# Gathers one block ahead, waits for the first owner and the SiLU table moved, the last two expert blocks' second product in fp32

## The chip, the cores and the metric

The kernel runs on one core of one Trainium2 chip. The metric is the device time of one execution in microseconds (us), as the median of several runs. TensorE (PE in the profile) multiplies matrices, VectorE (DVE), ScalarE (ACT) and GpSimd (POOL) do the elementwise work, SyncE (SP) issues most transfers, and GpSimd issues those that go through a list of rows.

## The reference

```python
x = L0_attn_hidden_states                                   # (8, 256, 256) float32
x = x + _L0_attn_ref(_layernorm(x), wq, wk, wv, wo, ...)    # 32 heads of 64, 8 key heads, rotary, causal softmax
x = x + _L0_ffn_ref(_layernorm(x), gate, w0, w1, wo)        # 8 experts of width 512, the best 2 of each token

# _L0_ffn_ref
gate_logits = jnp.einsum('bsd,de->bse', x, gate_kernel)
top_k_weights, top_k_indices = jax.lax.top_k(gate_logits, 2)
top_k_weights = jax.nn.softmax(top_k_weights)
...
h0 = jnp.einsum('bsd,edm->bsem', x, w0_kernel)
h1 = jnp.einsum('bsd,edm->bsem', x, w1_kernel)
inter = jax.nn.silu(h0) * h1
out = jnp.einsum('bse,bsem,emd->bsd', combine, inter, wo_kernel)
```

## The kernel before

**Attention.** There are 8 batches of 256 tokens and 8 key heads, so 64 turns `(b, g)`; the code writes out by hand what each engine does in each turn. In a turn TensorE makes the scores of four heads, transposes earlier probabilities, projects the queries of the turn two ahead (`next_q`), adds earlier heads into the output and does one other thing (`other_projection`: values, keys, or a step of the routing). VectorE works through four slots, one for each head: the row maxima (`maxima`), the reciprocals of the sums (`inverses`), and between them the rotary products of the coming queries (`rope_q`, tiles `by_cos` and `by_sin`, after slot 2). GpSimd adds these products (`rotated`) and divides the exponentials. TensorE can overwrite the projection bank only when `by_sin` is done. In the last two batches the free slots of VectorE also hold the routing of tokens to experts, by `routing_last(g, slot)` for batch 7: there `row_moments` and `row_newton` compute the normalisation of batch 6's rows, and turn `(7, 2)` is the one in which they stand.

**Experts.** The tokens are sorted by expert into 39 blocks of 128 rows (`BLOCKS`); the first 17 (`EARLY_BLOCKS`) hold only tokens of the first six batches. For block `j`: GpSimd gathers its rows from DRAM into one of three buffers (`gather(j)`, tile `xs`, `RING` = 3); TensorE transposes them (`tx`), ScalarE and VectorE split the transpose into a high and a low part (`x_copy`, `x_lo`), TensorE makes `h0` and `h1` (`hidden`, six matmuls of 512 columns each), ScalarE applies SiLU, VectorE multiplies (`gate_rows`, tile `raw`), TensorE transposes the product (`g_transposes`, `tg`) and multiplies it with the second weights (`output`, `yb`), VectorE weighs the result (`y_scale`, `y`), and GpSimd adds it to the output in DRAM (`scatter(j)`). Each scatter waits until the one before it has landed. GpSimd's loop is `gather(j + 3)`, then `scatter(j)`. Which expert owns a block is read by TensorE's sequencer from the tile `owners` into a register (`owner(j)`), from which it works out the weights' addresses (`first_addresses`).

Up to block 14 the second product is a plain fp32 product (L1694). From block 15 on (`THREE_FROM`) it is made of three products of high and low parts (L1711): ScalarE copies the expert's second weights (`second_split_hi`), VectorE makes their low part (`second_split_lo`, L1878) and that of the product (`g_lo`, L1871).

The weights of the eight experts come into SBUF at the end of the attention and during the first expert blocks; they too are split into parts, the last half of each in the block before it is needed (L1559).

## Time and profile before

| | us |
|---|---|
| runs | 795.3, 797.04, 797.36 |
| median | 797.04 |
| profiled execution, its own time | 795.58 |
| span of its trace (first to last instruction) | 793.8 |
| TensorE busy | 747.8 (94% of the span) |
| VectorE, ScalarE, GpSimd busy | 560.9, 505.5, 428.3 |

The profiled execution's own time is 1.78 us longer than the span of its trace. Times inside the trace count from the first instruction. In rows of a timeline, the brackets at the end say how long the engine had been idle and who released it. TensorE is busy for nearly the whole span, so the rows to look for are those in which it waits, and those at the end, where there is nothing left to overlap with.

### The profile page before, as it was taken

Reading aid. Unit: us, or ns where it says so; the run is one execution under the profiler, and the core shown is the slowest. Engines: PE = TensorE matmul, PEld = TensorE weight load, DVE = VectorE, ACT = ScalarE, POOL = GpSimd, SP = SyncE. Lnnn points to the kernel's source line nnn. Section 1 sums busy time; section 2 is a strip of 40 time slices with the busy share of each in tenths; the row PEclk is TensorE's granted clock in tenths of the full one; section 3 lists DMA queues with packets and bytes.
Section 4 is the critical chain, followed back from the end, with each engine's and each line's share of the span. In section 5 each row is a group of like instructions: output and inputs, shape, how many; then the busy total and the mean of one; then the engine's idle time right before and its main releaser. Section 6 shows DMA issues by size and latency. Waiting matters only on the chain.

```text
span 793.8 us, 19659 instructions
## 1 busy us (share of the span) xinstructions
PE 747.8 (94%) x6080; PEld 640.4 (81%) x6080; DVE 560.9 (71%) x2166; ACT 505.5 (64%) x1562; POOL 428.3 (54%) x673
## 2 busy tenths in 40 slices
PE   5799999999999999999999999999799999999993
PEld 5678888888888888888888888877577777888883
DVE  6887677667666757766775785888756656777772
ACT  2678877776776777677777667768554433555551
POOL 1466665656656556465565546555424544566552
PEclk9899999999999999999999999999999999999997
DMA  8343031212211211221221212123973232222330
GB/s 251 97 125 117 29 89 48 68 41 68 74 35 55 61 62 47 63 67 39 71 68 35 61 41 68 41 67 109 374 266 51 43 53 41 50 42 48 55 54 5
DMA packets 52854, 61.07 MB, mean 77 GB/s; under 512 B 10544, under 2 KB 45616, under 8 KB 52752
## 3 DMA queue, kind: packets, MB, share of 16 engines
q1 hardware_dynamic: 44816, 50.07, 20.6%
q0 software_dynamic: 7488, 9.36, 7.0%
q8 instruction: 51, 0.84, 0.5%
q10 hardware_dynamic: 448, 0.39, 0.3%
q14 instruction: 51, 0.42, 0.2%
HBM read 26.21 MB, written 9.32 MB: 45 GB/s over the span
## 4 chain that ended last, share of the span: by engine, by line
PE 72%; DVE 13%; issue 5%; DMA 4%; ACT 4%; POOL 1%; SPq 1%; POOLq 0%; DVEq 0%; ACTq 0%
PE h L1669 12%; PE attn_out L541 10%; PE projected L387 9%; PE probsT L501 9%; PE scores L488 8%; PE heads_out L520 5%; PE yb L1711 4%; PE projected L408 3%; PE heads_out L523 2%; PE yb L1694 2%; PE projected L365 2%; PE tg L1682 2%; DMA xs<-xn_rows,from_token 2%; DVE masked L759 1%; DVE masked L761 1%
## 5 line engine op out<-in xcount | busy, mean ns | idle before, releaser
L1011 POOL TENSOR_SCALAR probs<-exps,inv_sums 128x128 f32<-128x128 f32 x256 | 96.5, 377 | 215.2 <-DVE inv_sums L767 165.0
L626 ACT COPY pT<-probsT 128x384 f32<-128x384 f32 x256 | 121.7, 475 | 79.2 <-PE probsT L501 79.1
L617 ACT ACTIVATE exps<-masked,neg_max 128x128 f32<-128x128 f32 x256 | 103.1, 403 | 57.8 <-DVE neg_max L761 57.4
L501 PE MATMUL probsT<-identity,probs 128*128 128x128 f32 x768 | 130.2, 279 | 5.3 <-ACT pT L626 5.2
L619 ACT ACTIVATE exps<-masked,neg_max 128x256 f32<-128x256 f32 x256 | 127.3, 497 | 0.0
L1012 POOL TENSOR_SCALAR probs<-exps,inv_sums 128x256 f32<-128x256 f32 x256 | 124.7, 487 | 0.0
L1972 POOL DMA_INDIRECT out<-y,to_token x39 | 69.3, 1777 | 94.7 <-DVE y L1888 48.9
L387 PE MATMUL projected<-xT_hi,w 128*128 128x256 f32 x488 | 106.4, 298 | 2.5 <-DVE k_sin L749 1.6
L1669 PE MATMUL h<-experts_w,xsT_hi 128*128 x312 | 104.6, 416 | 4.0 <-DVE experts_w L1559 2.0
L488 PE MATMUL scores<-kT,qT 64*128 64x128 f32 (+1 forms) x1024 | 103.1, 340 | 5.6 <-DMA qT<-rotated 4.1
L761 DVE CUSTOM_DVE_ANT_0 masked<-scores,tables 128x256 f32<-128x256 f32 x256 | 107.5, 420 | 0.2 <-issue 0.2
L759 DVE CUSTOM_DVE_ANT_0 masked<-scores,tables 128x128 f32<-128x128 f32 x256 | 71.9, 281 | 46.1 <-PE scores L488 38.7
L501 PEld LDWEIGHTS probsT<-identity,probs 128*128 128x128 f32 x768 | 87.8, 142 | 19.2 <-issue 10.9
L997 POOL TENSOR_TENSOR rotated<-by_cos,by_sin 128x512 f32<-128x512 f32 x63 | 83.4, 1324 | 19.9 <-DVE by_sin L738 19.9
L488 PEld LDWEIGHTS scores<-kT,qT 64*128 64x128 f32 x1024 | 73.3, 189 | 20.0 <-issue 10.5
L767 DVE RECIPROCAL inv_sums<-sums 128x2 f32<-128x2 f32 x256 | 41.7, 163 | 66.5 <-ACT exps L619 64.9
L387 PEld LDWEIGHTS projected<-xT_hi,w 128*128 128x128 f32 x488 | 80.3, 192 | 5.5 <-DVE k_sin L749 3.0
L520 PE MATMUL heads_out<-pT,v_all 128*64 128x256 f32 x512 | 80.3, 392 | 0.6 <-ACT pT L626 0.6
L387 PE MATMUL projected<-xT_lo,w 128*128 128x256 f32 x244 | 69.2, 284 | 0.0
L1669 PEld LDWEIGHTS h<-experts_w,xsT_hi 128*128 128x128 f32 x312 | 53.4, 189 | 13.7 <-issue 6.4
L772 DVE TENSOR_TENSOR oT_lo<-heads_out,oT_hi 128x512 fp32r<-128x512 f32 x64 | 44.0, 687 | 25.8 <-ACT oT_hi L631 25.7
L1669 PE MATMUL h<-experts_w,xsT_lo 128*128 x156 | 61.5, 394 | 0.0
(208 smaller groups left out, 1683.1 us busy)
## 6 DMA issues: line engine op xcount, KB each, us to landing
qT<-rotated SPq DMA_DIRECT2D x254, 64.0 KB, 2.2
experts_w<-w_in SPq DMA_DIRECT2D x16, 512.0 KB, 7.6
kT<-k_cos SPq DMA_DIRECT2D x62, 128.0 KB, 3.4
raw<-w_attn SPq DMA_DIRECT2D x20, 256.0 KB, 3.0
experts_w_out<-w_out SPq DMA_DIRECT2D x8, 512.0 KB, 9.1
out<-x_all SPq DMA_DIRECT2D x8, 256.0 KB, 2.4
xn_rows<-raw SPq DMA_DIRECT2D x8, 256.0 KB, 2.7
x_all<-x SPq DMA_DIRECT2D x1, 1792.0 KB, 11.2
```

The lines of the kernel that those rows point to most:

```text
L387: mm = nc.tensor.matmul(bank[:, a * SEQ:(a + 1) * SEQ], part[:, at:at + P], x[:, b % 2, k, :], start=(i % 6 == 0), stop=(i % 6 == 5))
L488: mm = nc.tensor.matmul(s_bank[2 * pair + odd][:, tt * SEQ:tt * SEQ + (tt + 1) * P], qT[rows, g % 2, pair, tt * P:(tt + 1) * P], kT[rows, ...
L501: mm = nc.tensor.transpose(p_bank[:, at:at + P], probs[:, h, at:at + P], ident[:, :])
L520: mm = nc.tensor.matmul(o_bank[rows, pair * SEQ:(pair + 1) * SEQ], v, pT[:, n % 2, h, 0:2 * P], start=(pair == 0), stop=False, skip_group_ ...
L617: nc.scalar.activation(exps[:, h, 0:P], masked[:, h, 0:P], ACT.Exp, bias=neg_max[:, h, 0:1], scale=-1.0, accum_out=sums[:, h, 0:1])
L619: nc.scalar.activation(exps[:, h, P:3 * P], masked[:, h, P:3 * P], ACT.Exp, bias=neg_max[:, h, 1:2], scale=-1.0, accum_out=sums[:, h, 1:2] ...
L626: nc.scalar.copy(pT[:, n % 2, h, :], p_bank[:, 0:3 * P]).then_inc(pT_done, 1)
L761: nc.vector.tensor_tensor_reduce(masked[:, h, P:3 * P], s_bank[h][:, SEQ:2 * SEQ], mask[:, 0:2 * P], -(HD ** -0.5), 3e38, ALU.add, ALU.min ...
L997: nc.gpsimd.tensor_tensor(rotated[:, m % 2, :, :], by_cos[:, :, :], by_sin[:, :, :], ALU.add).then_inc(q_rotated, 1)
L1011: nc.gpsimd.tensor_scalar(probs[:, h, 0:P], exps[:, h, 0:P], inv_sums[:, h, 0:1], 1.0, ALU.mult, ALU.mult)
L1012: nc.gpsimd.tensor_scalar(probs[:, h, P:3 * P], exps[:, h, P:3 * P], inv_sums[:, h, 1:2], 1.0, ALU.mult, ALU.mult).then_inc(probs_done, 1)
L1669: mm = nc.tensor.matmul(ps[:, :], x[:, j % RING, k * P:(k + 1) * P], first_weights(expert, part, which * KT + k), start=(n == 0), stop=(n ...
```

## The change

Five things change, and nothing else in the program.

1. GpSimd issues each gather one block sooner: `gather(3)` ahead of the loop, then `gather(j + 4)` before `scatter(j)`.
2. At the start of the experts TensorE reads the first owner and works out its addresses between the transposes of block 0 and the last output product of the attention, no longer behind that product. The dummy SiLU that loads ScalarE's table goes from the end of the last attention turn to behind the last `out_hi`. In block 0 the split of block 1's rows (`x_copy(1)`, `x_lo(1)`) goes ahead of block 0's SiLU and gating, and `hidden(j)` waits for the SiLU of block `j - 1` where it waited for its gating.
3. In batch 7 `row_moments` goes from slot 2 to slot 3 of turn 2, behind the rotary products, and the first Newton step from there to slot 0 of turn 3.
4. Blocks 37 and 38 make their second product in fp32, with no split of the second weights or of the gated rows; their transposes go to two tiles in `raw` in place of `gT`.
5. Block 38 does its second half of work in halves of 256 columns (`last_block_ends`): `h1`, gating, transposes, copies and the second product, each half in a PSUM bank of its own. `output(37)` stands between `h0` and `h1` of block 38, and the transposes of block 37 ahead of `h0`.

```diff
-            if (b, g) == (LAST, 7):
-                nc.scalar.activation(r["sums"][:, 0, 0:1], r["sums"][:, 0, 0:1], SILU)
...
         out_hi(LAST, KV_HEADS - 1)
+        nc.scalar.activation(r["sums"][:, 0, 0:1], r["sums"][:, 0, 0:1], SILU)
...
-            if (g, slot) == (2, 2):
+            if (g, slot) == (2, 3):
                 rt["row_moments"](dve, LAST - 1)
-            if (g, slot) == (2, 3):
+            if (g, slot) == (3, 0):
                 rt["row_newton"](dve, 0, 1)
...
+        def last_block_ends(expert):
+            for half in range(2):
+                n = 0
+                for k in range(KT):
+                    for x, part in ((xT_hi, 0), (xT_hi, 1), (xT_lo, 0)):
+                        at = expert * 2 * WI + part * WI + (KT + k) * MLP + half * MLP // 2
+                        mm = nc.tensor.matmul(last_h1[half][:, 0:MLP // 2], x[:, LAST % RING, k * P:(k + 1) * P],
+                                              w[:, bass.ds(at, MLP // 2)], start=(n == 0), stop=(n == 3 * KT - 1))
+                        n += 1
+                mm.then_inc(h1_ps, 1)
+            pe.wait_ge(gT_done, LAST)
+            for half in range(2):
+                pe.wait_ge(gated_done, LAST + 1 + half)
+                for k in range(MT // 2):
+                    at = half * MLP // 2 + k * P
+                    mm = nc.tensor.transpose(last_tg[half][:, k * P:(k + 1) * P], gated[:, at:at + P], ident[:, :])
+                mm.then_inc(gT_ps, 1)
+            for half in range(2):
+                pe.wait_ge(gT_done, LAST + 1 + half)
+                for k in range(half * MT // 2, (half + 1) * MT // 2):
+                    mm = nc.tensor.matmul(last_yb[:, 0:EMB], gT_of(LAST)[:, k * P:(k + 1) * P], ...)
+            mm.then_inc(yb_ps, 1)
...
         x_transposes(0)
+        slots_ready(0)
+        expert = owner(0)
+        for n in range(4):
+            first_addresses(expert, n)
         attention_output()
         pe.wait_ge(xT_lo_done, 1)
-        expert = owner(0)
-        slots_ready(0)
...
-            pe.wait_ge(gated_done, j)
+            pe.wait_ge(silu_done, j)
...
+        last, expert = expert, following
+        g_transposes(LAST - 1)
+        pe.wait_ge(xT_lo_done, LAST + 1)
+        slots_ready(LAST)
+        hidden(LAST, expert, 0, nothing)
+        output(LAST - 1, last)
+        last_block_ends(expert)
...
         rt["row_newton"](dve, 0, 1)
+        x_lo(1)
         gate_rows(0)
-        x_lo(1)
...
         pool.wait_ge(r["out_started"], 16 * (BATCH - 1))
+        gather(RING)
         for j in range(BLOCKS):
-            if j + RING == EARLY_BLOCKS:
+            ahead = j + RING + 1
+            if ahead == EARLY_BLOCKS:
                 rt["gathers_ready"](pool, 1)
-            if j + RING < BLOCKS:
-                gather(j + RING)
+            if ahead < BLOCKS:
+                gather(ahead)
             scatter(j)
```

On TensorE at the start of the experts, the rows before are these: the end of the attention's last output product (`attn_out`), the read of the owner and the first matmuls of block 0. `ISA` is a register instruction of the sequencer, here one of the address computations.

```order
L541 MATMUL attn_out<-w_last,oT_lo 128x256
L541 MATMUL attn_out<-w_last,oT_hi 128x256
L1727 TENSOR_LOAD owners [waits xsT_lo_done]
L1727 ISA x2
L1669 ISA [waits slot_split]
L1669 MATMUL h<-experts_w,xsT_hi 128x512
L1669 ISA
L1669 MATMUL h<-experts_w,xsT_hi 128x512
L1669 MATMUL h<-experts_w,xsT_lo 128x512
```

The same engine after the change, from block 0's transposes on:

```order
L1667 MATMUL tx<-identity,xs 128x128 [waits xs_in0]
L1667 MATMUL tx<-identity,xs 128x128
L1765 TENSOR_LOAD owners [waits slot_split]
L1765 ISA x2
L1676 ISA x4
L1676 REGISTER_ALU
L541 MATMUL attn_out<-w_last,oT_hi 128x256 [waits o_lo_done]
L541 MATMUL attn_out<-w_last,oT_lo 128x256
```

One read of the owner, six register instructions and one register addition stand between the transposes and the output product; behind that product nothing stands ahead of the first matmul of `h`.

On VectorE in turn `(7, 2)` the rows before run from the maxima of slot 2 (L759, L761) to the rotary products; L1298 to L1303 are `row_moments`.

```order
L761 ISA masked,neg_max<-scores,tables 128x256
L761 ISA neg_max 128x1
L1298 BN_AGGR moments<-stats 128x2 x2
L1301 TENSOR_SCALAR newton<-moments 128x2 [waits route_step]
L1302 TENSOR_SCALAR newton<-newton 128x2 [waits route_step]
L1303 TENSOR_SCALAR newton<-newton 128x2 [waits route_step]
L767 RECIPROCAL inv_sums<-sums 128x2 [waits exp_done,route_step]
L737 TENSOR_TENSOR by_cos<-projected,tables 128x512 [waits q_rotated,q_ps]
L738 TENSOR_TENSOR by_sin<-projected,tables 128x512
```

And after the change, from the same place:

```order
L766 RECIPROCAL inv_sums<-sums 128x2 [waits exp_done]
L736 TENSOR_TENSOR by_cos<-projected,tables 128x512 [waits q_rotated,q_ps]
L737 TENSOR_TENSOR by_sin<-projected,tables 128x512
L758 ISA masked,neg_max<-scores,tables 128x128 [waits s_ps,exp_done]
L758 ISA neg_max 128x1
L760 ISA masked,neg_max<-scores,tables 128x256
L760 ISA neg_max 128x1
L1297 BN_AGGR moments<-stats 128x2 x2
L1300 TENSOR_SCALAR newton<-moments 128x2 [waits route_step]
L1301 TENSOR_SCALAR newton<-newton 128x2 [waits route_step]
L1302 TENSOR_SCALAR newton<-newton 128x2 [waits route_step]
```

The products come directly behind the reciprocal, and the moments stand where the products of this turn have just been handed to GpSimd.

At the end, VectorE had these rows before, from the low part of the second weights for block 37 to the last weighing:

```order
L1878 TENSOR_TENSOR second_lo<-experts_w_out,second_hi 128x1024 [waits second_hi_done]
L1871 TENSOR_TENSOR gT_lo<-tg,gT_hi 128x512 [waits gT_done]
L1853 TENSOR_TENSOR raw<-h,raw 128x512 [waits gT_ps,h1_ps,silu_done]
L1888 TENSOR_SCALAR y<-yb,row_weight 128x256 [waits y_out1,yb_ps,weight_done]
L1875 TENSOR_LOAD owners
L1875 ISA x2
L1876 ISA
L1878 TENSOR_TENSOR second_lo<-experts_w_out,second_hi 128x1024 [waits second_hi_done]
L1871 TENSOR_TENSOR gT_lo<-tg,gT_hi 128x512 [waits gT_done]
L1888 TENSOR_SCALAR y<-yb,row_weight 128x256 [waits y_out2,yb_ps,weight_done]
```

After the change these stand there, from the weighing of block 36 on:

```order
L1947 TENSOR_SCALAR y<-yb,row_weight 128x256 [waits y_out0,yb_ps,weight_done]
L1947 TENSOR_SCALAR y<-yb,row_weight 128x256 [waits y_out1,yb_ps,weight_done]
L1912 TENSOR_TENSOR raw<-h,raw 128x256 [waits h1_ps,gT_ps,silu_done]
L1912 TENSOR_TENSOR raw<-pairs,raw 128x256 [waits h1_ps]
L1947 TENSOR_SCALAR y<-ranks,row_weight 128x256 [waits y_out2,yb_ps,weight_done]
```

Both splits of the second weights and both low parts are gone, and the last gating stands behind the weighing of block 37 in two halves.

## Rows read from the trace of the kernel before

**Rows 1.** The page: chain of work that ended last, by engine.
```profile
PE 72%; DVE 13%; issue 5%; DMA 4%; ACT 4%; POOL 1%; SPq 1%; POOLq 0%; DVEq 0%; ACTq 0%
```

**Rows 2.** Timeline of TensorE, start of the experts: start us, us, instruction, idle before.
```profile
571.39 0.20 PEld L1653 LDWEIGHTS tx<-identity,xs 128*128 128x128 f32 x2 [1.41 <-DMA xs<-xn_rows,from_token]
571.39 0.44 PE L1653 MATMUL tx<-identity,xs 128*128 128x128 f32 x2 [1.16 <-DMA xs<-xn_rows,from_token]
571.63 0.39 PE L541 MATMUL attn_out<-w_last,oT_hi 128*128 128x256 f32 x1
...
573.96 0.72 PE L1669 MATMUL h<-experts_w,xsT_hi 128*128 x2 [0.62 <-issue]
...
578.64 0.73 PE L1669 MATMUL h<-experts_w,xsT_hi 128*128 x2 [1.41 <-DVE xsT_lo L1865]
```

**Rows 3.** Timeline of VectorE, same stretch: add of the output, low part of block 1.
```profile
573.37 0.69 DVE L779 TENSOR_TENSOR x_all<-x_all,attn_out 128x512 f32<-128x512 f32 x1 [0.44 <-PE attn_out L541]
...
576.17 0.16 DVE L1310 SCALAR_TENSOR_TENSOR newton<-newton 128x2 f32<-128x2 f32 x1
...
578.06 0.42 DVE L1865 TENSOR_TENSOR xsT_lo<-tx,xsT_hi 128x256 fp32r<-128x256 f32 x1
```

**Rows 4.** TensorE's sequencer by line: owner (571 to 576 us), addresses; ns min/median/max.
```profile
L1727 PEldq TENSOR_LOAD <-owners x2: 311/402/493, 573.0 to 575.0; - x2
...
L1662 PEldq FUSED_REGOPS  x5: 60/79/88, 579.8 to 580.6; - x5
```

**Rows 5.** Tile xs: who waited for it (us, times); then TensorE's timeline at block 19.
```profile
  PEld tx L1653: 4.3, 6
  PE tx L1653: 1.9, 3
...
678.82 0.44 PE L1653 MATMUL tx<-identity,xs 128*128 128x128 f32 x2 [0.41 <-DMA xs<-xn_rows,from_token]
```

**Rows 6.** Line 1301 (ns min/median/max), then timelines of turns (7, 2) to (7, 4).
```profile
L1301 DVE TENSOR_SCALAR newton<-moments x8: 168/169/995, 124.5 to 575.2; 128x2 f32<-128x2 f32 x8
...
530.96 0.29 DVE L759 CUSTOM_DVE_ANT_0 masked<-scores,tables 128x128 f32<-128x128 f32 x1 [1.44 <-PE scores L488]
...
519.94 0.51 PE L1216 MATMUL projected<-both,squares 128*128 128x96 bf16 x12 [1.53 <-DVE by_sin L738]
...
527.84 0.39 PE L408 MATMUL projected<-w,xT_hi 128*128 128x256 f32 x1
```

**Rows 7.** Chain of work: transposes, one `h`, three-part product, fp32 product; start, us.
```profile
682.10 0.44 PE tg L1682 x4
682.53 1.40 PE h L1669 x6
...
684.15 1.43 PE yb L1711 x12
...
651.89 1.73 PE yb L1694 x8
```

**Rows 8.** Timelines of the end; then landing times of the last three scatters (tile y).
```profile
774.07 0.65 PE L1669 MATMUL h<-experts_w,xsT_hi 128*128 x2
...
781.90 0.71 PE L1711 MATMUL yb<-second_hi,gT_hi 128*128 128x256 f32 x4 [2.44 <-DVE second_lo L1878]
...
784.29 0.48 DVE L1888 TENSOR_SCALAR y<-yb,row_weight 128x256 f32<-128x256 f32 x1 [1.89 <-PE yb L1711]
...
776.09 1.93 POOL L1972 DMA_INDIRECT out<-y,to_token  x1 [2.96 <-DMA out<-y,to_token]
780.90 2.32 POOL L1972 DMA_INDIRECT out<-y,to_token  x1 [2.88 <-DVE y L1888]
785.55 1.55 POOL L1972 DMA_INDIRECT out<-y,to_token  x1 [2.33 <-DVE y L1888]
...
DMA to landing us min/median/max: 2.7/3.1/3.5
```

**Rows 9.** Windows at the end: us, busy time of each engine, granted clock, DMA.
```profile
783.00:784.30 1.30, 1.11 (x6) 0.81 (x4) 0.01 (x1) 0.00 (x0) 0.23 (x1) 0.50 0.05 1
```

More of the change, by code:

```diff
@@ L1635, in experts, with in_parts, gT_of, half_columns @@
     LAST = BLOCKS - 1
+    gT_ends = {LAST - 1: r["raw"][:, 0, :], LAST: r["raw"][:, 1, :]}
+    last_yb = r["rank_bank"]
+    last_h1, last_tg = (h1, r["pair_bank"]), (tg, tx)
+    def in_parts(j):
+        return THREE_FROM <= j < LAST - 1
+    def gT_of(j):
+        return gT_ends.get(j, gT)
+    def half_columns(half):
+        return slice(half * MLP // 2, (half + 1) * MLP // 2)
     def split_half(j):
@@ L1693, in output, with output_parts @@
             for k in range(MT):
-                mm = nc.tensor.matmul(yb[:, 0:EMB], gT[:, k * P:(k + 1) * P], w_out[:, bass.ds(expert * WO + k * EMB, EMB)],
+                mm = nc.tensor.matmul(yb[:, 0:EMB], gT_of(j)[:, k * P:(k + 1) * P], w_out[:, bass.ds(expert * WO + k * EMB, EMB)],
                                       start=(k == 0), stop=(k == MT - 1))
             mm.then_inc(yb_ps, 1)
-        def output_parts(j, between=None):
+        def output_parts(j):
             i = j - THREE_FROM
@@ L1707, in output_parts @@
                     pe.wait_ge(gT_lo_done, i + 1)
-                    if between:
-                        between()
                 for k in range(MT):
@@ L1713, in output_parts @@
                     n += 1
+            mm.then_inc(yb_ps, 1)
[19 more added lines that the diff above has]
+                for k in range(half * MT // 2, (half + 1) * MT // 2):
+                    mm = nc.tensor.matmul(last_yb[:, 0:EMB], gT_of(LAST)[:, k * P:(k + 1) * P],
+                                          w_out[:, bass.ds(expert * WO + k * EMB, EMB)],
+                                          start=(k == 0), stop=(k == MT - 1))
             mm.then_inc(yb_ps, 1)
@@ L1741, in tensor @@
         following = owner(1)
-        for j in range(1, BLOCKS):
+        for j in range(1, LAST):
             last, expert = expert, following
@@ L1762, in tensor @@
             hidden(j, expert, 1, next_addresses)
-            if j < LAST:
-                x_transposes(j + 1)
+            x_transposes(j + 1)
             outputs_ready(j - 1)
-            if j < LAST:
-                output(j - 1, last)
+            output(j - 1, last)
             if j == EARLY_BLOCKS - 1:
@@ L1778, in tensor @@
                 rt["pairs"](pe, 1)
-        def last_transposes():
-            g_transposes(LAST)
-        output_parts(LAST - 1, last_transposes)
-        output(LAST, expert)
+        last, expert = expert, following
[5 more added lines that the diff above has]
+        last_block_ends(expert)
     def scalar(act):
@@ L1802, in g_copy, with g_copy_half @@
                 return
-            nc.scalar.copy(gT, tg[:, :]).then_inc(gT_done, 1)
+            nc.scalar.copy(gT_of(j), tg[:, :]).then_inc(gT_done, 1)
+        def g_copy_half(half):
+            act.wait_ge(gT_ps, LAST + 1 + half)
+            nc.scalar.copy(gT_of(LAST)[:, half_columns(half)], last_tg[half][:, 0:MLP // 2]).then_inc(gT_done, 1)
         def second_split_hi(j):
@@ L1830, in scalar @@
         x_copy(0)
-        for j in range(BLOCKS):
+        for j in range(LAST):
             if j == 2:
@@ L1835, in scalar @@
                 act.wait_ge(gated_done, j)
+            if j == 0:
+                x_copy(1)
             silu(j)
@@ L1838, in scalar @@
                 g_copy(j - 1)
-            if j < LAST:
                 x_copy(j + 1)
-            if j >= THREE_FROM:
+            if in_parts(j):
                 second_split_hi(j)
             side_work(j)
-        g_copy(LAST)
+        g_copy(LAST - 1)
+        act.wait_ge(gated_done, LAST)
+        silu(LAST)
+        g_copy_half(0)
+        g_copy_half(1)
     def vector(dve, attention_add):
@@ L1853, in gate_rows, with gate_last_rows @@
             nc.vector.tensor_tensor(gated, h1[:, :], act_h, ALU.mult).then_inc(gated_done, 1)
+        def gate_last_rows():
+            dve.wait_ge(silu_done, LAST + 1)
+            dve.wait_ge(gT_ps, LAST)
+            for half in range(2):
+                dve.wait_ge(h1_ps, LAST + 1 + half)
+                cols = half_columns(half)
+                nc.vector.tensor_tensor(gated[:, cols], last_h1[half][:, 0:MLP // 2], act_h[:, cols], ALU.mult).then_inc(gated_done, 1)
         def x_lo(j):
@@ L1887, in y_scale @@
             dve.sem_inc(passed, 1)
-            nc.vector.tensor_scalar(y[:, j % RING, :], yb[:, 0:EMB], weight[:, j % RING:j % RING + 1], None,
+            nc.vector.tensor_scalar(y[:, j % RING, :], (last_yb if j == LAST else yb)[:, 0:EMB], weight[:, j % RING:j % RING + 1], None,
                                     ALU.mult).then_inc(y_done, 1)
@@ L1944, in vector @@
         for j in range(BLOCKS):
-            if j >= THREE_FROM:
+            if in_parts(j):
                 second_split_lo(j)
                 g_lo(j)
-            if j < LAST:
+            if j < LAST - 1:
                 gate_rows(j + 1)
-                if j < LAST - 1:
-                    x_lo(j + 2)
+                x_lo(j + 2)
             side_work(j)
             y_scale(j)
+            if j == LAST - 1:
+                gate_last_rows()
     def gpsimd(pool):
```

8 lines of the change are left out of this document (4 added, 4 removed).

## The prediction

> **What bounds the kernel now.** The page first: the chain of work that ended last is TensorE for 72% and VectorE for 13% [rows 1]. An edit gains what it takes out of TensorE's waits, or from the tail, where nothing overlaps. So I went through TensorE's timeline for the rows in which it waits. There are four places that the change touches. At the start of the experts TensorE stands still for 0.62 us for the owner's register work, and for 1.41 us until block 1's low part is there [rows 2]. Six times the transposes of a block wait for its gather [rows 5]. In turn (7, 2) TensorE waits 1.53 us for `by_sin` [rows 6]. At the end it idles 2.44 us, waits for the split weights of block 38, and then weighing and scatter follow in series [rows 8]. Between them the expert blocks run with TensorE full.
>
> **Start of the experts: +0.3 of a possible 2.0 us.** Before, the output product starts at 571.63, directly behind the transposes of block 0, the owner is read at its end, and `h` starts at 573.96 [rows 2]. The owner's read starts at 573.0 [rows 4], so read, checks and one address take 0.96 us. After, all of this stands between the transposes (dispatched at 571.4, when the gather has landed) and the output product, with four more register instructions; each takes 0.06 to 0.09 us [rows 4] and, with the gap behind it, I take 0.14. The read itself may take 0.31 in place of 0.49 [rows 4]. So the product starts at about 571.5 + 0.96 - 0.18 + 4 x 0.14 = 572.85, some 1.2 us later than before. Taking 1.42 us (12 matmuls), it lets `h` of block 0 start at 574.3, 0.3 later than before: what was hidden behind the product is now ahead of it.
>
> VectorE pays too. Its add of the output waits for that product; from its start at 573.37 to the end of the first Newton step at 576.33 it has 2.96 us to do [rows 3], and in the new order `x_lo(1)` comes behind this. Add at 574.6, Newton to 577.55, the weights' choice and the low part (0.42) to 578.15, and `h` of block 1 at 578.3, where it stood at 578.64. The gating that stood ahead is out of the way, but the row work that now comes later takes most of the gain. If the sequencer hid the owner's work, `h` of block 1 could start 1.41 + 0.62 = 2.0 us sooner; if each step came out at the dear end (0.49 for the read, 0.19 each for the addresses), 0.1 later than before. I take 0.3. The moved SiLU takes ScalarE out of the last turn, but what follows there waits for the first gather at 571.39 anyway; in its new place it is covered by the same wait, and uncovered it would cost about the time of a table load before `x_copy(0)`. The wait of `hidden(j)` for SiLU in place of gating matters only here: elsewhere the gating is done well before.
>
> **Gathers: 1.8 us.** A late gather is one that lands after TensorE has finished `h`. Six times the weight loads waited, 4.3 us in all, and three times the matmuls, 1.9 us [rows 5]; the first of each, 1.41 and 1.16 [rows 2], is the very first gather, which stays where it is. So between 0.75 and 2.9 us is left, at blocks 6, 7, 11, 17 and 19. I take the middle, 1.8: at block 19 the wait is booked as 0.41 [rows 5], but the transposes started 0.81 us after the last matmul of `h`, where 0.23 is usual, since matmuls overlap. One block is about 5 us, more than any of these delays. The gather's wait (transposes and low part of the block whose buffer it takes) is over before GpSimd comes to it, as these stand ahead of `y` in VectorE's order. Behind the waiting gather on GpSimd is only the scatter, and it waits for its `y` anyway. `gather(17)` now waits for the late pairs just before the scatter of block 13; these are done 1 us before that block's `y`, so it costs nothing, and at most the 1 us of its issue.
>
> **Turn (7, 2): +0.35 of 1.5 us.** `by_sin` can be 1.6 us sooner without the moments ahead of it, so TensorE's wait of 1.53 goes [rows 6]. But VectorE has no idle time from there to 529, so its order only changes what is late next: the values' projection of turn (7, 3), which before started at 527.84, right as `by_sin` of that turn ended [rows 6]. VectorE has to do the same work before that point. What it can save is a stall: L1301 takes 0.17 and once took 0.99 [rows 6], in this very turn, while GpSimd was adding two tiles. In the new place GpSimd has just been handed the rotary products to add, so it may be caught again; the Newton step, a slot later, will not be. I take 0.35, with 0 and 1.5 as bounds; a gain that passes 527.84 is kept, since at 530.96 VectorE waits 1.44 us for TensorE [rows 6].
>
> What the Trainium skill says of it: by its page "SBUF — State Buffer" (section "Who interferes with whom"), a VectorE instruction in a two-port mode or with two SBUF inputs, and a GpSimd instruction that reads SBUF, shut each other out, and the one that starts later waits for the whole of the other. By that rule the moments go to the worst place, behind a GpSimd add, and this term would be nearer 0 than 1.5; the 0.99 above agrees with it.
>
> **The end: 1.9 us.** Before, `h` of block 38 starts at 774.07 and the last `y` at 784.29 [rows 8]. After, from the same 774.07: transposes 0.44, `h0` 1.40, product of block 37 in fp32 1.73 (0.3 dearer than 1.43 in parts) [rows 7], both halves of `h1` 1.43 (12 matmuls of 256 columns, as in the three-part product): 779.07. Then the second half's gating (0.15 + 0.42, a 128x256 operation of VectorE [rows 3]), its transposes to 780.0 and its copy to 780.45; the product of the first half (half of 1.73) fills that gap to 780.75, the second half follows to 781.65, and `y` starts at 781.8: 2.5 us sooner. No split weights are waited for.
>
> But the last scatter waits for the one before to land, and they come one behind the other: 776.09, 780.90, 785.55, landing after 3.1, 3.5 and 2.7 us [rows 8]; from landing to the next issue I take 0.87, as between the scatters of the blocks before. The scatter of block 36 stays at 776.09 and lands at 779.2. That of block 37 then goes at 780.05 and not 780.90. With its 3.5 us the last one goes at 784.4, a gain of 1.15. With the issue time of the last (1.55 against 2.32 and 1.93 [rows 8], which ran beside VectorE's low parts of the weights, now gone), both get 0.4 to 0.8 shorter and the last goes at about 783.3, a gain of 2.2. The `y` would be ready for 783.1. I take 1.9. What comes behind the last landing (785.55 + 2.7 = 788.3, 5.5 us ahead of the end of the span) is not touched.
>
> **Sum.** 0.3 + 1.8 + 0.35 + 1.9 = 4.35 us, against the profiled execution: 795.58 - 4.35 = 791.2. That execution lies 1.46 under the median of the runs shown; against the median the forecast is 797.04 - 4.35 = **792.7 us**. A measurement of this kernel can hardly tell less than 0.3% (2.4 us) from no change: its own three runs lie 0.26% apart.
>
> **The rivals.**
> - *The owner's work is hidden after all* and block 1 starts 2.0 us sooner, or the relief of turn (7, 2) carries through with 1.5: 1.2 to 2.9 us more, about 790.7. For it: elsewhere the sequencer runs ahead of the matmuls. Against: here it must pass the wait for the gather first. Chance 0.2.
> - *The scatters bind.* GpSimd's chain of scatters, one waiting for the landing of the other, goes at about 4.9 us a block from block 24 on, as TensorE does. If it can't go faster, blocks 17 and 19 give nothing back (0.8 of the 1.8) and the last scatter leaves with 0.5 gained: 0.3 + 1.0 + 0.35 + 0.5 = 2.15, 794.9. For it: most scatters waited for a landing, not for `y`. Against: after late ones it went at 4.65. Chance 0.17.
> - *The change doesn't do what it says*: the gathers were late for the transfer's own sake (those at blocks 7 and 19 took 4.0 us to land), and the start comes out even. Then only about 1.9 of the end is left, 795.1. Chance 0.05.
> - *Slower: TensorE's clock falls.* At the end it was granted 0.50, that is 1.2 of 2.4 GHz, behind the idle 2.44 us [rows 8, 9]. The new start adds 1.2 us of idleness to a stretch in which TensorE already waits for heads and gather. If the clock fell there and stayed down for d us, the blocks would cost d/2 more: it decides from d = 8.7 on, and at 14 us the time is 797.04 - 4.35 + 7 = 799.7. Against it: the stretch before, with waits of 1.16 and 1.41 us, ran at full clock. Chance 0.05.
>
> By its page "TensorE: Matmul & The Clock Gate" (Part 1) the Trainium skill has the array's rate follow how busy it has lately been; the fall behind the idle time agrees, and one more short pause would by that page change nothing.
>
> **How the numbers follow.** The sum as forecast has 0.53, with 791.3 to 794.2 as its own range. The range that is to hold 8 in 10 reaches to the hidden owner and the binding scatters: 789.6 to 795.3. Faster by over 0.3% means under 794.65: the forecast nearly whole (0.5), the first rival (0.2) and a third of the second and third (0.07), 0.77. Within 0.3%: 0.17. Slower: 0.06, the clock and something that I don't see.
>
> **What would show it.** Right: `attn_out` of the last batch starts some 1.4 us behind the first transposes, and `h` of block 1 waits for `xsT_lo` by under a microsecond; no `tx` waits for a gather but block 0's; `ranks` in turn (7, 2) no longer waits for `by_sin`, while the values' projection of (7, 3) does; no `second_lo` for block 37 and 38, last `y` about 2.5 us sooner against `h` of block 38, last scatter released by a landing. Wrong: an owner's read that overlaps, transposes that wait for gathers still, a last scatter that is released by `y`, a granted clock under 1.00 before the last microseconds.

## The result and the profile after

The changed kernel takes 794.06 us (median of 13 runs), the kernel before 797.03 in the runs beside it: ratio 0.9961, 95% interval 0.9952 to 0.9971, or 3.1 us less (2.3 to 3.8). The forecast was 4.35 us less. Of its four terms the turn and the end came out at their size, the gathers gave less on the mean of the traces, and the start of the experts, which was to give 0.3, cost 0.3 to 1.5.

The page of the changed kernel, chain of work that ended last, where [rows 1] had 72% and 13%:

```profile
PE 76%; DVE 13%; issue 4%; ACT 4%; DMA 1%; SPq 0%; POOL 0%; POOLq 0%; DVEq 0%; ACTq 0%
```

TensorE's share has grown although the kernel is shorter, as waits went away. That matmuls also took longer such a share can't show: two later kernels without that loss (`owner_first`, `lo_ahead`) have the same line on their pages. TensorE's timeline at the start of the experts shows it (start us, us, instruction, idle before):

```profile
572.70 0.44 PE L1667 MATMUL tx<-identity,xs 128*128 128x128 f32 x2 [1.63 <-DMA xs<-xn_rows,from_token]
574.20 0.55 PE L541 MATMUL attn_out<-w_last,oT_hi 128*128 128x256 f32 x1 [1.07 <-issue]
...
576.90 1.05 PE L1683 MATMUL h<-experts_w,xsT_hi 128*128 x2
...
581.44 0.63 PE L1683 MATMUL h<-experts_w,xsT_hi 128*128 x2
```

The output product starts 1.50 us behind the transposes (forecast 1.45). Then it takes 2.70 us to `h` of block 0 where 1.42 was reckoned, and a pair of `h` matmuls 1.05 where [rows 2] had 0.72. The windows say why. First the changed kernel, then the kernel before over the second stretch (us, busy time of PE, PEld, DVE, ACT, POOL, granted clock, DMA share, GB/s):

```profile
572.00:574.20 2.20, 0.44 (x3) 0.23 (x3) 0.90 (x4) 1.53 (x3) 0.00 (x0) 0.81 1.03 403
574.20:579.80 5.60, 5.60 (x21) 4.91 (x21) 2.45 (x11) 0.00 (x0) 0.95 (x1) 0.50 1.03 403
```

```profile
574.20:579.80 5.60, 4.19 (x19) 2.94 (x19) 3.87 (x20) 2.75 (x4) 0.46 (x1) 1.00 1.03 405
```

The granted clock is 0.50, that is 1.2 of 2.4 GHz, for the whole 5.6 us in which the output product and the first `h` run; by windows of 0.2 us it was there for 6.8 us, from 573.4 to 580.2. It fell behind 1.63 us of waiting for the gather and 1.07 us for the owner's register work, with only two transposes between them.

Turn (7, 2), timelines of TensorE, VectorE and GpSimd. TensorE's wait of 1.53 us for `by_sin` [rows 6] is gone; what it waits for now is `by_sin` of the next turn:

```profile
529.09 0.39 PE L408 MATMUL projected<-w,xT_hi 128*128 128x256 f32 x1 [0.58 <-DVE by_sin L737]
```

```profile
520.46 1.24 DVE L1300 TENSOR_SCALAR newton<-moments 128x2 f32<-128x2 f32 x1
```

```profile
520.40 1.27 POOL L996 TENSOR_TENSOR rotated<-by_cos,by_sin 128x512 f32<-128x512 f32 x1
```

The tile `xs`: who waited for it (us, times). [rows 5] had six waits of the weight loads and three of the matmuls; now the first gather alone is left:

```profile
  PEld tx L1667: 1.9, 1
  PE tx L1667: 1.6, 1
```

The end, timelines of TensorE, VectorE and GpSimd (against [rows 8]), and a window over the last matmuls, for the clock (against [rows 9]):

```profile
775.26 0.71 PE L1683 MATMUL h<-experts_w,xsT_hi 128*128 x2
...
776.74 1.89 PE L1708 MATMUL yb<-experts_w_out,raw 128*128 x8
...
781.00 1.99 PE L1749 MATMUL ranks<-experts_w_out,raw 128*128 x8
```

```profile
783.16 0.48 DVE L1947 TENSOR_SCALAR y<-ranks,row_weight 128x256 f32<-128x256 f32 x1 [2.66 <-PE ranks L1749]
```

```profile
776.99 1.55 POOL L2032 DMA_INDIRECT out<-y,to_token  x1 [3.04 <-DMA out<-y,to_token]
780.52 1.55 POOL L2032 DMA_INDIRECT out<-y,to_token  x1 [1.99 <-DMA out<-y,to_token]
784.43 1.55 POOL L2032 DMA_INDIRECT out<-y,to_token  x1 [2.35 <-DVE y L1947]
```

```profile
782.00:785.00 3.00, 0.98 (x5) 0.53 (x3) 0.48 (x1) 0.00 (x0) 0.65 (x2) 1.00 0.02 0
```

The clock no longer falls before the last matmul: the idle 2.44 us in which TensorE waited for split weights are gone.

**How the two traces stand to each other.** The first turns of the attention, the same code in both, ended 1.60 us later in the trace of after, and that is chance: in the twelve further traces that offset lies between -0.06 and +4.1 us. So I compare stretches, not times from the start. Four of them hold all that the change touches: turns (7, 2) and (7, 3); from the first transpose of block 0 to the first matmul of block 1; from `h` of block 5 to `h` of block 20; from `h` of block 37 to the end of the last weighing.

| us, by trace | turns (7, 2), (7, 3) | transposes 0 to block 1 | blocks 5 to 20 | block 37 to last `y` |
|---|---|---|---|---|
| before | 18.54 | 7.25 | 84.75 | 15.61 |
| after | 18.21 | 8.74 | 82.82 | 13.65 |
| gain | 0.33 | -1.49 | 1.93 | 1.96 |

### The profile page after: what moved, and what is told of

The parts are those of the page before. It is cut to its first block, busy times and chain, and to the rows that moved or that the text cites. A ratio compares the mean times of both kernels' runs of the same rounds, so it can differ in the third digit from the quotient of the medians.

```text
span 792.7 us, 19641 instructions
## 1 busy us (share of the span) xinstructions
PE 750.6 (95%) x6078; PEld 643.7 (81%) x6078; DVE 557.8 (70%) x2163; ACT 503.9 (64%) x1561; POOL 426.7 (54%) x673
## 4 chain that ended last, share of the span: by engine, by line
PE 76%; DVE 13%; issue 4%; ACT 4%; DMA 1%; SPq 0%; POOL 0%; POOLq 0%; DVEq 0%; ACTq 0%
PE h L1683 14%; PE attn_out L541 10%; PE projected L387 9%; PE probsT L501 9%; PE scores L488 9%; PE heads_out L520 6%; PE yb L1723 4%; PE yb L1708 3%; PE projected L408 3%; PE heads_out L523 2%; PE projected L365 2%; PE tg L1696 2%; DVE masked L758 1%; DVE masked L760 1%; ACT exps L619 1%
```

## The experiments

Twelve runs; each ratio is to the kernel before, run on the same chip. This table gives what decides about the start, from TensorE's timeline (idle time ahead of block 0's transposes; gap between them and the product; product to first matmul of block 1), with the granted clock from 574.20 to 579.80, the same window in every trace.

| kernel | idle | gap | clock | product to block 1 | transposes to block 1 |
|---|---|---|---|---|---|
| before | 1.16 | 0 | 1.00 | 7.01 | 7.25 |
| after | 1.63 | 1.07 | 0.50 | 7.24 | 8.74 |
| `again` | 1.93 | 1.07 | 0.70 | 6.27 | 7.78 |
| `moments_back` | 1.57 | 1.07 | 0.70 | 6.07 | 7.58 |
| `silu_back` | 2.31 | 1.07 | 0.73 | 6.07 | 7.58 |
| `start_only` | 1.80 | 1.06 | 0.70 | 6.42 | 7.92 |
| `before_owner` | 2.08 | 1.06 | 0.70 | 7.44 | 8.94 |
| `fillers` | 0 | 1.08 | 1.00 | 5.54 | 7.05 |
| `short_gap` | 1.73 | 0.42 | 1.00 | 5.57 | 6.43 |
| `owner_behind` | 1.54 | 0 | 1.00 | 5.56 | 5.76 |
| `owner_first` | 1.71 | 0 | 1.00 | 5.55 | 5.75 |
| `lo_ahead` | 1.66 | 0 | 1.00 | 4.95 | 5.15 |

By windows of 0.2 us the clock was at 0.50 for 6.8 us in the trace of the changed kernel and for 3.4 us in each of the five others in which it fell. It was at 1.00 from 560 to 590 us in the other eight traces, those of `gathers_only` and `end_only` included; these two have the start of the kernel before, and take 7.24 and 7.25 us from the transposes to block 1.

### `owner_behind`: the owner's work behind the product again

```diff
         x_transposes(0)
-        slots_ready(0)
-        expert = owner(0)
-        for n in range(4):
-            first_addresses(expert, n)
         attention_output()
         pe.wait_ge(xT_lo_done, 1)
+        expert = owner(0)
+        slots_ready(0)
```

> The changed kernel, but TensorE reads the first owner and works out its addresses behind the last output product again, as before. Theory A (the owner's work ahead of the product left TensorE idle for a further 1.07 us, its clock fell to half from 574.2 to 579.8, and that ate the start's gain): the product follows the transposes within 0.25 us, takes 1.42 and not 2.5 us, the granted clock stays at 1.00 up to 600, and the first matmul of block 1 comes at about 578.6 in place of 581.44 of the changed kernel's trace; 2.3 to 2.9 us faster than the changed kernel, about 791.5, a ratio of 0.993 to the kernel before. Rival B (the clock falls anyway, because the heads now end earlier and TensorE idles 1.6 us for the first gather): half clock from 573 on, at most 1 us better than the changed kernel, 793 to 794. Rival C (the start of block 1 is bound by VectorE's row work alone, and the clock costs nothing beside it): block 1 starts where it does in the changed kernel, 794.

Measured: 792.33 us, ratio 0.9946 (0.9928 to 0.9964). Its timeline of TensorE, and its clock:

```profile
570.94 0.44 PE L1667 MATMUL tx<-identity,xs 128*128 128x128 f32 x2 [1.54 <-DMA xs<-xn_rows,from_token]
571.14 0.36 PE L541 MATMUL attn_out<-w_last,oT_hi 128*128 128x256 f32 x1
...
573.57 0.73 PE L1683 MATMUL h<-experts_w,xsT_hi 128*128 x2 [0.75 <-issue]
...
576.70 0.73 PE L1683 MATMUL h<-experts_w,xsT_hi 128*128 x2
```

```profile
574.20:579.80 5.60, 5.60 (x28) 4.23 (x27) 4.17 (x21) 3.83 (x6) 0.99 (x2) 1.00 1.02 405
```

The clock stays up, and block 1 starts 5.76 us behind the transposes, 3.0 us sooner than in the changed kernel and 1.5 sooner than before. By the trace theory A holds, and rivals B and C fall. The times alone would not show it: the interval overlaps that of the changed kernel (0.9952 to 0.9971).

### `owner_first`: the owner's work ahead of the gather's wait

```diff
-        x_transposes(0)
         slots_ready(0)
         expert = owner(0)
         for n in range(4):
             first_addresses(expert, n)
+        x_transposes(0)
         attention_output()
```

> The changed kernel, but the read of the first owner and its addresses stand ahead of block 0's transposes, so that the sequencer does them while it would wait for the first gather. Theory A (the sequencer's register work is what must not stand between a landed gather and the product; the clock then stays up): no idle time but the one in front of the transposes, product directly behind them, h of block 0 some 0.6 us sooner than with the owner behind the product, block 1 bound by VectorE's row work at about 578.3 to 578.6; 2.5 to 3.1 us faster than the changed kernel, about 791.2, ratio 0.9925. Rival B (the idle time in front of the transposes alone lets the clock fall): as the changed kernel less 1 us, 793. Rival C (the read itself waits for the split of the weights that lands late): the transposes come later than the gather's landing and nothing is won.

Measured: 790.96 us, ratio 0.993 (0.9912 to 0.9947). The timeline of TensorE:

```profile
572.37 0.44 PE L1667 MATMUL tx<-identity,xs 128*128 128x128 f32 x2 [1.71 <-DMA xs<-xn_rows,from_token]
...
578.12 0.72 PE L1683 MATMUL h<-experts_w,xsT_hi 128*128 x2 [0.86 <-DVE xsT_lo L1924]
```

The register work is hidden, but block 1 starts as far behind the product as in `owner_behind` (5.55 and 5.56 us). VectorE's chain from the product's end (add, row work, low part of block 1) is done 5.39 us behind the product's start in both, and TensorE waits 0.86 for it where it waited 0.75 for the owner. The medians of these two lie 1.4 us apart, but their intervals overlap and the traces show no difference. Against the changed kernel the gain is clear of the noise: this interval and that of the changed kernel (0.9952 to 0.9971) don't meet.

### `short_gap`: read ahead of the product, addresses behind it

The two lines `for n in range(4): first_addresses(expert, n)` are taken out of the changed kernel's start.

> The changed kernel with the read of the owner still ahead of the product, but its addresses behind it: the gap between transposes and product falls from 1.07 to about 0.55 us, and some 0.5 us of register work stands between product and block 0's first matmul instead. Theory A: less idle time at once, and the total in these 5 us as before; if the clock stays up, block 1 comes 5.55 us behind the product's start, which is 0.5 us earlier: 2.2 us faster than the changed kernel, 791.8; if it falls for a shorter time, between. Rival B (what is between the transposes and the product doesn't matter once TensorE has idled 1.6 us): the clock falls all the same and 0.5 us is won, 793.5.

Measured: 792.96 us, ratio 0.9941 (0.9926 to 0.9956), clock 1.00 throughout. By the trace that is theory A; the time lies between the two that were expected.

```profile
573.07 0.44 PE L1667 MATMUL tx<-identity,xs 128*128 128x128 f32 x2 [1.73 <-DMA xs<-xn_rows,from_token]
573.93 0.38 PE L541 MATMUL attn_out<-w_last,oT_hi 128*128 128x256 f32 x1 [0.42 <-issue]
...
579.50 0.73 PE L1683 MATMUL h<-experts_w,xsT_hi 128*128 x2 [0.86 <-DVE xsT_lo L1922]
```

### `fillers`: TensorE kept busy while it waits for the gather

```diff
+        for n in range(14):
+            nc.tensor.transpose(tx[:, n % 2 * P:(n % 2 + 1) * P], ident[:, :], ident[:, :])
         x_transposes(0)
```

> The changed kernel with 14 transposes of the identity added on TensorE ahead of block 0's, into the bank that block 0's transposes then overwrite; they fill the idle time in which TensorE waits for the first gather, and change nothing else. Theory A (the half clock comes from the idle time, 1.63 us for the gather with 1.07 us for the owner's work close behind): with the first of the two filled, the granted clock stays at 1.00 to 600, the product of the attention takes 1.42 and not 2.5 us, and the first matmul of block 1 comes 5.55 us behind the product's start, as in the two runs with the clock up, in place of 7.24: 1.7 us faster than the changed kernel, some 792.4, ratio to the kernel before 0.994. Rival B (the owner's register work itself, between two matmuls, holds TensorE at half rate): as the changed kernel, 794.1, 0.996, half clock from 574 to 580.

Measured: 793.53 us, ratio 0.9949 (0.993 to 0.9968).

```profile
570.99 1.75 PE L1768 MATMUL tx<-identity 128*128 128x128 f32 x14
572.70 0.44 PE L1667 MATMUL tx<-identity,xs 128*128 128x128 f32 x2
574.21 0.36 PE L541 MATMUL attn_out<-w_last,oT_hi 128*128 128x256 f32 x1 [1.08 <-issue]
...
579.75 0.72 PE L1683 MATMUL h<-experts_w,xsT_hi 128*128 x2 [0.85 <-DVE xsT_lo L1926]
```

```profile
574.20:579.80 5.60, 4.73 (x27) 3.82 (x27) 3.43 (x16) 2.27 (x4) 0.95 (x1) 1.00 1.03 405
```

This is the sharpest of the traces: same landing of the gather as in the changed kernel (572.7), same gap of 1.08 us behind it, but useless work in place of the first wait, and block 1 starts at 579.75 and not at 581.44. The register work by itself costs nothing more than its length; the idle time around it cost the other 1.7 us. At full clock the start is 7.05 us against 7.25 before: the gain of 0.2 is close to the 0.3 of the forecast. The times don't show that the fillers pay: 0.9949 and 0.9961 have overlapping intervals.

### `again` and `silu_back`: does it recur, and has the SiLU a part in it?

`again` is the changed kernel unaltered; `silu_back` has the dummy SiLU at the end of turn (7, 7) as before.

> The changed kernel itself, once more, for a second trace and times on the same chip as the three runs beside it. Theory A (the idle 2.7 us around block 0's transposes let the clock fall each time): the clock falls to half at some point between the product's start and 2 us behind it and comes back within 3.5 to 5.6 us; 794.0, ratio 0.996. Rival (the fall in its first trace was chance, as other executions miss it): clock 1.00 throughout, block 1 5.55 us behind the product's start, 792.5.

> The changed kernel with the dummy SiLU that loads ScalarE's table at the end of the last attention turn again, as before. TensorE's last heads then end some 0.4 us later, as ScalarE hands them over later, and it waits 1.2 and not 1.6 us for the first gather; the transposes come no later. Theory A (idle time decides): with 0.4 us less of it the clock may stay up, then 1.7 us faster than the changed kernel (792.4); if it falls still, no difference (794.0), since the gather is the last wait either way. Rival (the load of the table was worth something of its own): slower than the changed kernel by more than 0.5 us.

Measured: 794.07 us, 0.996 (0.9945 to 0.9975), and 795.0 us, 0.9961 (0.9947 to 0.9975). The clock fell in both. In `again` (same columns as above):

```profile
573.00:574.00 1.00, 0.47 (x4) 0.50 (x5) 0.51 (x3) 0.00 (x0) 0.00 (x0) 1.00 1.02 406
574.00:575.00 1.00, 1.00 (x8) 1.00 (x7) 0.00 (x0) 0.00 (x0) 0.66 (x1) 0.57 1.04 394
575.00:576.00 1.00, 1.00 (x6) 1.00 (x5) 0.04 (x1) 0.00 (x0) 0.29 (x1) 0.50 1.03 410
576.00:577.00 1.00, 1.00 (x3) 0.72 (x3) 0.97 (x2) 0.00 (x0) 0.00 (x0) 0.50 1.05 418
577.00:578.00 1.00, 1.00 (x5) 0.76 (x4) 0.90 (x6) 0.00 (x0) 0.00 (x0) 0.72 1.02 406
```

It fell 0.6 us into the product and was back after 3.4 us; that cost 0.7 (6.27 us from product to block 1 against 5.55), not the 1.7 of the first trace. The same kernel paid a different price in its two traced executions. That it idled longer here (1.93 and 2.31 us) comes from a first gather that landed later, so `silu_back` did not make the shorter wait that it was meant to make, and whether the SiLU's place alone would keep the clock stays open. That its move is worth anything in itself these times don't show: ratio 0.9961 without it, 0.996 and 0.9961 with it.

### `before_owner` and `start_only`: the start's parts on the kernel before

`before_owner` moves the owner's work ahead of the product in the kernel before, nothing else; `start_only` makes all edits of the second part of the change there.

> The kernel before with only this edit: read of the first owner and its addresses between block 0's transposes and the attention's product. In the kernel before, TensorE reaches the transposes later (1.16 to 1.4 us idle). The product comes 1.2 us later, the gating of block 0 still stands ahead of block 1's low part. Theory A without a fall of the clock: block 1 starts 1.2 us later, as VectorE's add, row work, gating and low part follow the product in series (7.0 us from product to block 1, as in the trace before): 1.2 us slower, ratio 1.0015. Theory A with the fall: some 2.3 to 2.9 us slower, ratio 1.003 to 1.0036. Rival C (the owner's work is free, as the register work behind the product only moved): no change, ratio 1.000.

> The kernel before with the whole second part of the change (owner ahead of the product, the SiLU's place, the order of block 1's split, the wait for the SiLU), and nothing of the other parts. The forecast had it 0.3 us faster. Now, with the clock down for some 5 us behind the transposes: block 1 some 1.6 us later against turn (7, 7) in the trace, and of that up to 1 us given back at blocks 6 to 19 where the gathers are late by chance and not TensorE: ratio 1.0005 to 1.002. If the clock stays up: 0.1 us faster, ratio 1.000.

Measured: 797.88 us, 1.0004 (0.9989 to 1.0019), and 797.81 us, 1.0007 (0.9996 to 1.0019). In TensorE's timelines, first `before_owner`, then `start_only`:

```profile
575.52 0.56 PE L541 MATMUL attn_out<-w_last,oT_hi 128*128 128x256 f32 x1 [1.06 <-issue]
...
582.96 0.73 PE L1669 MATMUL h<-experts_w,xsT_hi 128*128 x2 [1.40 <-DVE xsT_lo L1867]
```

```profile
575.10 0.36 PE L541 MATMUL attn_out<-w_last,oT_hi 128*128 128x256 f32 x1 [1.06 <-issue]
...
581.52 0.73 PE L1668 MATMUL h<-experts_w,xsT_hi 128*128 x2 [0.22 <-DVE xsT_lo L1868]
```

The owner's move alone makes the start 1.7 us longer (8.94 against 7.25). With block 1's split ahead of block 0's gating, the wait for `xsT_lo` falls from 1.40 to 0.22, and the start is 0.7 longer. One half of the edit takes back what the other wins. Neither kernel shows its loss outside the noise of its times: 1.7 us would be 1.0021, just above the interval of `before_owner`, for which 1.003 or more was expected; 0.7 us would be 1.0009, inside that of `start_only`. In their traces blocks 5 to 20, with the old loop of gathers, took 83.6 and 83.7 us where that of before took 84.75, so the gathers' waits were shorter; whether the later start or chance did that, these runs don't tell.

### `lo_ahead`: the low part of block 1 ahead of the Newton step

```diff
         rt["row_moments"](dve, BATCH - 1)
+        x_lo(1)
         rt["row_newton"](dve, 0, 1)
-        x_lo(1)
         gate_rows(0)
```

> The run with the owner's read ahead of block 0's transposes, and in it the low part of block 1 (with its weights' choice) ahead of the first Newton step of the last rows on VectorE in place of behind it. In that run TensorE waited 0.86 us for this low part, which came 4.97 us behind the product's start. Theory: the three Newton instructions (0.6 us) and some slack are no longer ahead of it, block 1's matmuls follow block 0's without a wait, and their start moves 0.6 to 0.9 us ahead: about 790.2, ratio 0.9922 to the kernel before. Rival (the copy on ScalarE that the low part reads is late instead): 0 to 0.3 us.

Measured: 790.93 us, ratio 0.9921 (0.99 to 0.9941). TensorE's wait shrinks as reckoned:

```profile
580.40 0.73 PE L1683 MATMUL h<-experts_w,xsT_hi 128*128 x2 [0.27 <-DVE xsT_lo L1924]
```

The transposes are 5.15 us back, 0.6 less than in `owner_first`. The medians of the two are equal (790.93, 790.96), so this last step is shown by the trace alone. These two are the fastest kernels of the study, 3.1 us under the changed one.

### `gathers_only`, `end_only`, `moments_back`: the other three parts

`gathers_only` is the kernel before with the gathers' loop of the change, `end_only` with its treatment of blocks 37 and 38; `moments_back` is the changed kernel with

```diff
-            if (g, slot) == (2, 3):
+            if (g, slot) == (2, 2):
                 rt["row_moments"](dve, LAST - 1)
-            if (g, slot) == (3, 0):
+            if (g, slot) == (2, 3):
                 rt["row_newton"](dve, 0, 1)
```

> The kernel before with only the gathers issued one block sooner. The forecast's term, and what the two traces show between block 5 and block 20 (1.94 us): no block but block 0 waits for its gather, 1.8 to 1.95 us faster than before, about 795.1, ratio 0.9977. Rival (the scatters of the blocks behind, each waiting for the landing of the one before, bind once TensorE no longer waits for gathers): under 1 us, ratio 0.999, and y waits for its buffer.

> The kernel before with only the change of the end: blocks 37 and 38 with an fp32 second product, block 38 in halves. The forecast's term and the two traces (1.96 us from h of block 37 to the end): the last weighing 2 us sooner against h of block 37, the last scatter released by it, 1.9 us faster than before, about 795.1, ratio 0.9976. Rival (the scatters bind again as block 37's leaves when block 36's has landed): about 1.1 us, ratio 0.9986.

> The changed kernel with the moments and the first Newton step of batch 6's rows in slots 2 and 3 of turn (7, 2) again, as before. The forecast's term: 0.35 us slower than the changed kernel (794.4), which is under what medians tell; in the trace the wait for by_sin in turn (7, 2) comes back at 1.5 us, and from turn (7, 4) on everything lies 0.34 us later against turn (7, 1) than in the changed kernel. Rival (the relief of 1.2 us that turn (7, 3) had is lost for another reason than VectorE's load): more than 0.8 us or nothing between turns (7, 1) and (7, 4).

Measured: `gathers_only` 794.38 us, 0.9963 (0.9949 to 0.9978); `end_only` 795.41 us, 0.9974 (0.9963 to 0.9985); `moments_back` 793.99 us, 0.9959 (0.9942 to 0.9975). Who waited for `xs` in `gathers_only`, the last weighing of `end_only`, and TensorE in turn (7, 2) of `moments_back`:

```profile
  PEld tx L1653: 1.8, 1
  PE tx L1653: 1.6, 1
```

```profile
785.08 0.48 DVE L1944 TENSOR_SCALAR y<-ranks,row_weight 128x256 f32<-128x256 f32 x1 [2.66 <-PE ranks L1750]
```

```profile
521.90 0.51 PE L1215 MATMUL projected<-both,squares 128*128 128x96 bf16 x12 [1.53 <-DVE by_sin L737]
```

Blocks 5 to 20 took 82.72 us in `gathers_only`, and 82.79 to 82.87 in all nine other traces with the new loop. In the four with the old loop they took 84.75, 84.16, 83.62 and 83.70: how late a gather lands is chance, and the trace of before was the dearest of the four. On their mean of 84.06 the new loop is worth 1.24 us, not 1.93. From block 37 to the last `y` it is 13.62 to 13.65 us in all traces with the new end and 15.51 on the mean of the four without (15.06 to 16.27), so 1.86 us. The two turns take 18.54 in `moments_back` and 18.21 in the changed kernel: 0.33 us, which no median shows, but the six traces with the old order agree within 0.02 us, and so do the eight with the new one.

The times of `gathers_only` say more than its trace: the ratio is 3.0 us (1.8 to 4.1), where 1.8 to 1.95 was expected and the stretch gives 1.24 on the mean. `end_only` has 2.1 (1.2 to 3.0). These two and `start_only` (0.6 dearer) add up to 4.5 us, where the whole change is worth 3.1 (2.3 to 3.8). The intervals are wide enough for both, so whether the gathers give nearer 1.2 or 1.8 us, or more, stays open.

## Why the prediction was right, and where it was wrong

**The sum.** The time fell as forecast and into the range that was given, 1.4 us above the 792.7. With means over the traces: turn 0.33, gathers 1.24, end 1.86, and the start -0.67 (7.92 us on the mean of the five kernels with the change's start and the fallen clock, 7.25 before): 2.76 us, against 2.97 between the medians. The forecast had 0.35 + 1.8 + 1.9 + 0.3 = 4.35. The 2.76 are stretches of traces; the times of the parts run alone add up to more, as said above.

**The start is the step that failed.** "What was hidden behind the product is now ahead of it" was right, and so was its price: 1.50 us from transposes to product, 5.55 from there to block 1 at full clock, 7.05 together where the working gave 6.9. What was wrong is the weighing of the fourth rival, the clock, at 0.05 and as a thing that matters from 8.7 us on. The argument against it was that TensorE had waited 1.16 and 1.41 us before and stayed at full clock. That is true of each wait alone: traces with 1.16 to 1.71 us and no gap behind it, with 1.73 and a gap of 0.42, or with the gap alone, kept it. But the edit puts its 1.07 us right behind the first wait, and in all six traces with both the clock fell to 1.2 GHz, for 3.4 us in five of them and 6.8 in the first, at a price of 0.4 to 1.7 us from the product to block 1 (the least in `before_owner`, 7.44 against 7.05). That is less than half of the time at the lower clock, which the rival had reckoned: at full clock TensorE waits 0.85 us for VectorE in this stretch, and that wait hides part of it. The mechanism was named and its place too; that a small fall would take the sign of the start's own term was not asked.

By the page "TensorE: Matmul & The Clock Gate" (Part 1) of the Trainium skill the array's clock goes by how busy it was of late. The six falls and the run with the fillers agree; my sentence that one more short pause would by that page change nothing does not hold here, since pauses that follow each other closely have to be taken together.

**Gathers, 1.8: mechanism right, size taken from one trace.** No `tx` waits but block 0's, as forecast, and against the trace of before the gain is 1.93. But a late transfer's delay is chance, and the mean of four traces makes it 1.24; the times of `gathers_only` (3.0, 1.8 to 4.1) say more, and why they do no run shows. The rival that the scatters bind fell: blocks 17 and 19 gave back their waits too.

**Turn (7, 2), 0.35: right in size, partly by luck.** The path was as foreseen: the wait of 1.53 goes, 1.3 us are won up to turn (7, 3), and all but 0.33 is lost again at the values' projection, now behind `by_sin`. But the stall that the working quoted was not saved. The moments were caught again: L1300 took 1.24 us, from 520.46 on, while GpSimd added its two tiles from 520.40 to 521.67, where it had been 0.99 in the old place. What paid was a second stall, for which the working showed no row: the first instruction of the Newton step, which also stood beside a GpSimd add before (timelines of VectorE, before and after):

```profile
520.35 0.90 DVE L1308 SCALAR_TENSOR_TENSOR newton<-newton 128x2 f32<-128x2 f32 x1
```

```profile
523.07 0.30 DVE L1307 SCALAR_TENSOR_TENSOR newton<-newton 128x2 f32<-128x2 f32 x1
```

That is 0.60 won against 0.25 lost, 0.35 together; the working had said only that the Newton step would not be caught in its new slot. That the one starting later waits for the other is the rule of the page "SBUF — State Buffer" ("Who interferes with whom") of the Trainium skill, from the prediction. The trace agrees: L1300 ended 0.03 us behind GpSimd's add.

**The end, 1.9: right.** On the clock of the trace of before (all times less the 0.84 by which block 37 lies later) the last `y` starts at 782.3, where the working had 781.8, and the last scatter at 783.6, where it had 783.3. Against `h` of block 38 the last `y` is 2.3 us sooner, not 2.5. One detail was wrong: the last scatter is released by `y` and not by a landing, as scatter and landing before it took 1.55 and 2.69 us in place of 2.32 and 3.5. That cost little: the earlier landing was not waited for, and the `y` that bound instead was 0.5 us later than reckoned.

**SiLU and its wait, 0: right** as far as times tell.

## What to carry to other kernels

Before you put register work or a small wait on TensorE, look at what idle time already lies in front of it: two pauses that are harmless alone can together lower the clock, and the matmuls behind them pay. Put such work ahead of a wait that exists anyway, where it hides, rather than behind it; the changed start cost 0.7 us with the owner's work behind the transposes, and won 1.5 with it ahead of them. And take the price of a transfer that is late by chance from several traces, not from one.

## What the hardware showed unexpectedly

- Fourteen useless transposes (1.75 us) in a wait made the start of the experts shorter in the trace: with them the clock held at 1.00 through 1.08 us of idle time behind, and the next stretch took 5.54 us in place of 6.1 to 7.2. The median was lower too (793.53 us), but not clear of the noise.
- The same program lost the clock at different points: 0.8 us ahead of the product in the first trace, 0.6 us into it in `again`. In the near kin `moments_back` and `silu_back` it was 1.1 us into it. So its price differs from execution to execution, and single traces can't give it.
- The first gather took 5.9 to 7.1 us from issue to landing, with the same code for it in all traces, beside transfers of some 400 GB/s. From 600 us on gathers took 2.8 us on the median and 5.0 at most. That alone moves the start of the experts by a microsecond.
- An operation of VectorE on 128x2 elements that takes 0.16 us at the start of the experts took 0.90 or 0.91 in all six traces with the old order of turn (7, 2), and 0.30 in the eight with the new one. Such a stall is worth looking for before a small operation is moved.
